# Self-attention of a fused decoder: the causal mask applied on the way out of PSUM, and a new order of the row and context loads

**Profile.** The page is one execution under the profiler, slowest core; times in us unless marked ns, Lnnn a source line. Parts: engine busy times, 40 slices in busy tenths (PEclk is TensorE's granted clock), DMA queues, the critical chain, the costliest instruction groups (busy, mean ns, idle before and its releaser), DMA issues.

```text
span 200.6 us, 4246 instructions; the slowest of 8 cores (199.4 to 200.6 us)
## 1 busy us (share of the span) xinstructions
PE 188.0 (94%) x1691; PEld 142.9 (71%) x1691; DVE 108.2 (54%) x240; ACT 115.1 (57%) x280; POOL 54.5 (27%) x58
## 2 busy tenths in 40 slices
PE   8899899889899999999998899989999998989995
PEld 8756567747565665545388899878688786769994
DVE  5267777896464765401043361369898884123421
ACT  2238697347594476555344565432877768852662
POOL 5705656710099992000011300141000000104000
PEclk9999999999999999999999999999999999999999
DMA  6999950000000699975990000299300000000000
GB/s 131 257 244 265 357 198 3 2 0 3 0 0 2 136 209 213 199 165 189 304 327 24 0 5 0 100 327 287 128 3 0 3 0 5 3 0 0 3 0 11
DMA packets 3746, 20.58 MB, mean 103 GB/s; under 512 B 561, under 2 KB 1061, under 8 KB 2703
## 3 DMA queue, kind: packets, MB, share of 16 engines
q1 hardware_dynamic: 3727, 20.32, 36.9%
HBM read 15.65 MB, written 0.06 MB: 78 GB/s over the span
## 4 chain that ended last, share of the span: by engine, by line
PE 70%; DVE 11%; DMA 7%; ACT 3%; issue 3%; POOL 2%; SPq 2%; DVEq 0%
PE ps L1042 10%; PE ps L690 7%; PE ps L1330 7%; PE ps L1321 7%; DMA arena<-in_ctx 7%; PE ps L1035 6%; PE ps L1036 5%; PE ps L1244 5%; PE ps L1230 4%; PE ps L116 3%; DVE xa_MX L822 2%; DVE xa_MP L833 2%; PE ps L521 2%; PE ps L528 2%; PE ps L656 1%
## 5 line engine op out<-in xcount | busy, mean ns | idle before, releaser
L798 ACT ACTIVATE arena<-ps 125x448 f32<-125x448 f32 x96 | 48.1, 545 | 20.8 <-PE ps L1036 12.7
L833 DVE TENSOR_REDUCE xa_MP<-ps 112x1 f32<-112x500 f32 (+1 forms) x66 | 41.2, 674 | 15.0 <-PE ps L690 14.6
L1357 ACT ACTIVATE arena<-ps,consts 128x112 f32<-128x112 f32 x64 | 17.3, 361 | 11.8 <-PE ps L1330 11.8
L184 POOL TENSOR_TENSOR ln_rstd<-ln_var,minus_half 112x1 f32<-112x1 f32 x9 | 5.1, 568 | 58.5 <-DVE ln_var L168 58.5
L1042 PE MATMUL ps<-arena,ytw 125*64 125x448 f32 x96 | 20.6, 551 | 0.0
L116 PE MATMUL ps<-minus_half 128*128 128x128 f32 x132 | 19.3, 293 | 0.9 <-POOL euler L1587 0.9
L116 PEld LDWEIGHTS ps<-minus_half 128*128 128x128 f32 x132 | 17.9, 208 | 2.2 <-issue 1.1
L1230 PE MATMUL ps<-Q,KS 128*125 128x224 f32 x96 | 18.3, 285 | 0.8 <-ACT arena L798 0.4
L1230 PEld LDWEIGHTS ps<-Q,KS 128*125 128x125 f32 x96 | 15.6, 186 | 4.7 <-issue 1.8
L1035 PE MATMUL ps<-Q,YH 128*125 128x448 f32 x48 | 18.9, 394 | 0.0
L1036 PE MATMUL ps<-QM,YLM 128*125 128x448 f32 x48 | 17.5, 365 | 0.0
(11 more groups left out here) (175 smaller groups left out, 294.8 us busy)
## 6 DMA issues: line engine op xcount, KB each, us to landing
W<-in_w SPq DMA_DIRECT2D x4, 2048.0 KB
KS<-W SPq DMA_DIRECT2D x12, 375.0 KB, 6.8
arena<-in_a SPq DMA_DIRECT2D x2, 512.0 KB, 11.0
arena<-in_a SPq DMA_DIRECT2D x1, 1024.0 KB, 6.9
arena<-in_a SPq DMA_DIRECT2D x3, 256.0 KB, 8.1
V<-in_fold SPq DMA_DIRECT2D x1, 768.0 KB, 14.8
arena<-in_ctxT SPq DMA_DIRECT2D x1, 750.0 KB, 11.8
arena<-in_ctx SPq DMA_DIRECT2D x1, 672.0 KB
```

What stands on the lines that cost most here:

```text
L798: nc.scalar.activation(K.PT[:, st % 2, i, :], K.ps[0:TT, self.SCORE_BANKS[n % len(self.SCORE_BANKS)], 0:UC], ACT.Exp, scale=self.scale).th ...
L833: nc.vector.tensor_reduce(K.xa_MP[rows, i:i + 1], K.ps[rows, self.MAX_BANKS[n % len(self.MAX_BANKS)], 0:KC], axis=AX.X, op=ALU.max).then_i ...
```

**Old kernel.**

| | before |
|---|---|
| time, median of 3 runs | 203.07 us (202.5 to 203.63) |
| span of the profiled execution (slowest of 8 cores) | 200.6 us |
| spans of the 8 cores | 199.4 to 200.6 us |
| TensorE / VectorE / ScalarE / GpSimd busy | 94% / 54% / 57% / 27% |
| granted TensorE clock | 0.999 to 1.000 on every core |
| chain that ended last, by engine | PE 70%, DVE 11%, DMA 7%, ACT 3%, POOL 2% |

**Computes.**

```python
def _mha(x, y, ..., causal):                     # 16 heads of width 32, C1 = 128
    xn, yn = _ln(x, lnx_g, lnx_b), _ln(y, lny_g, lny_b)
    q, k, v = (einsum('btc,hcd->bhtd', t, w) for t, w in ((xn, wq), (yn, wk), (yn, wv)))
    a = softmax(einsum('bhsd,bhtd->bhst', q, k) * D ** (-0.5), axis=-1)
    if causal:
        mask = (arange(t)[None, :] > arange(s)[:, None])
        a = a * mask                             # after the softmax: the sums are over all keys
    o = einsum('bhst,bhtd->bhsd', a, v).transpose(0, 2, 1, 3).reshape(...)
    x_out = x + o @ li1_w + li1_b
    h = gelu(_ln(x_out, ln3_g, ln3_b) @ li2_w + li2_b)
    return x_out + h @ li3_w + li3_b

def decoder(xx, ee):                             # xx: 56 tokens of 128; ee: context, 1500 x 64
    x = _ln(xx, ln1_g, ln1_b)
    x = x + _mha(x, x, a1..., causal=True)       # 56 keys: the part that is changed
    x = _ln(x, ln2_g, ln2_b)
    return x + _mha(x, ee, a2..., causal=False)  # normalises the context rows ee
# behind it: a mixture of 8 experts, a second cross-attention over the context, a second mixture
```

**Change tried.** The mask leaves the weights before the division: GpSimd's and VectorE's masking are gone. In its place VectorE, not ScalarE, takes the turned weights out of PSUM and multiplies them by a turned mask (constants grow from 56 to 120 columns for it). VectorE's order becomes sum 0, divide 0, sum 1, divide 1, mask 0, mask 1. One of the three background jobs of TensorE and ScalarE ahead of the turning moves behind it. The context's rows are loaded ahead of the row vectors, of which only the first is loaded early; the addition that needs it stands behind the first context mean on VectorE.

```diff
-ROWS = ["ln2_g", "ln2_b", "a1_li1_b", "a1_li3_b", "a2_li1_b", "a2_li3_b", "bo", "bg"]
+ROWS = ["a1_li1_b", "ln2_g", "ln2_b", "a1_li3_b", "a2_li1_b", "a2_li3_b", "bo", "bg"]
-CONSTS = [("ident", 128), ("mask", SQ), ("minus_block", 4), ...]
+CONSTS = [("ident", 128), ("mask_turned", 120), ("minus_block", 4), ...]
+    def pe_turn(self, pe, b):
+        pe.wait_ge(self.normed, b + 1)
+        for g in range(4 * b, 4 * b + 4):
+            last = nc.tensor.transpose(ps[:, 2 + b, 120 * (g % 4):120 * (g % 4) + 120],
+                                       self.E[0:120, 2 * g:2 * g + 2, :].rearrange("p h t -> p (h t)"),
+                                       self.K.ident[0:120, 0:120])
+        last.then_inc(self.tr_done, 1)
     def pe_values(self, pe):
-        for b in range(2):
-            ... (the same turning)
-        self.K.keep_clock(7, 3)
         pe.wait_ge(self.v_copied, 2)
         pe.wait_ge(self.tr_copied, 2)
     def act_values(self, act):
-        for b in range(2):
-            act.wait_ge(self.tr_done, b + 1)
-            nc.scalar.copy(self.AT[:, 4 * b:4 * b + 4, :], ps[:, 2 + b, 0:480].rearrange("p (g s) -> p g s", g=4)
-                           ).then_inc(self.tr_copied, 1)
         total(0)
+        divide(0)
         total(1)
-        o.then(self.apply_mask(nc.vector, 1))
-        dve.wait_ge(self.masked, 1)
-        divide(0)
         divide(1)
-    def apply_mask(self, eng, b):
-        e = self.half(b)
-        return eng.tensor_tensor(e, e, over(self.K.mask[0:120, :], 8), ALU.mult)
-    def pool_mask(self, pool):
-        pool.wait_ge(self.sum_done, 1)
-        self.apply_mask(self.K.nc.gpsimd, 0).then_inc(self.masked, 1)
+    def dve_mask(self, dve):
+        for b in range(2):
+            dve.wait_ge(self.tr_done, b + 1)
+            nc.vector.tensor_tensor(self.AT[:, 4 * b:4 * b + 4, :], ps[:, 2 + b, 0:480].rearrange("p (g s) -> p g s", g=4),
+                                    over(self.K.mask_turned, 4), ALU.mult).then_inc(self.tr_copied, 1)
 # SyncE
             sp.dma_start(ctxT, d["ctxT"]).then_inc(ctxT_loaded, 16)
-            sp.dma_start(rows[:, :, :], d["rows"]).then_inc(rows_loaded, 16)
             for r in (slice(0, 112), slice(112, TT)):
                 sp.dma_start(ctx[r, :, :], keys[r]).then_inc(ctx_loaded, 16)
+            sp.dma_start(rows[:, 0:1, :], d["rows"][:, 0:1, :]).then_inc(row_loaded, 16)
             sp.dma_start(a1[:, 3 * 512:4 * 512], d["a1"][:, 3 * 512:4 * 512]).then_inc(a1o_loaded, 16)
             sp.dma_start(fold[:, 0:3 * 512], d["fold"][:, 0:3 * 512]).then_inc(fold_loaded, 16)
+            sp.dma_start(rows[:, 1:, :], d["rows"][:, 1:, :]).then_inc(rows_loaded, 16)
 # GpSimd
-            sa.pool_mask(pool)
 # TensorE
             sa.pe_scores(pe)
-            bg.pe(pe, 3)
+            bg.pe(pe, 2)
+            sa.pe_turn(pe, 0)
             K.keep_clock(7, 2)
+            sa.pe_turn(pe, 1)
+            K.keep_clock(7, 3)
             sa.pe_values(pe)
             ...
             xl0.pe_fold(pe, range(2))
+            bg.pe(pe, 1)
             ln3a.pe(pe)
 # ScalarE
             sa.act_exp(act)
-            bg.act(act, 3)
+            bg.act(act, 2)
             sa.act_values(act)
             ...
             ff1.act(act)
-            bg.act(act, 1)
+            bg.act(act, 2)
             load_table(ACT.Exp)
 # VectorE
             sa.dve_normalise(dve, o)
-            dve.wait_ge(rows_loaded, 16)
+            sa.dve_mask(dve)
+            bg.dve_mean(dve, o, 0)
+            dve.wait_ge(row_loaded, 16)
             sa_out.dve_base(o)
-            bg.dve_mean(dve, o, 0)
             bg.dve_mean(dve, o, 1)
             ln3a.dve(dve, o, lambda: sa_out.dve_copy(o))
             bg.dve_variance(dve, o, 0)
+            dve.wait_ge(rows_loaded, 16)
             ff1_out.dve_base(o)
 # constants
-    mask = (np.arange(SQ)[None, :] > (p % 64)[:, None])
+    mask = ((p % 64)[:, None] > (np.arange(120) % 64)[None, :])
```

More of the change, by code:

```diff
@@ L51 @@
 FIRST_ROWS = ["ln1_g", "ln1_b"]
-ROWS = ["ln2_g", "ln2_b", "a1_li1_b", "a1_li3_b", "a2_li1_b", "a2_li3_b", "bo", "bg"]
-CONSTS = [("ident", 128), ("mask", SQ), ("minus_block", 4), ("own_head", PAIR), ("denominator", 128), ("key_sum", 32)]
+ROWS = ["a1_li1_b", "ln2_g", "ln2_b", "a1_li3_b", "a2_li1_b", "a2_li3_b", "bo", "bg"]
+CONSTS = [("ident", 128), ("mask_turned", 120), ("minus_block", 4), ("own_head", PAIR), ("denominator", 128), ("key_sum", 32)]
 def offsets(parts):
@@ L297, in __init__ @@
         self.sc_done, self.sub_done, self.exp_done = s("sa_scores_done"), s("sa_sub_done"), s("sa_exp_done")
-        self.sum_done, self.masked, self.normed = s("sa_sum_done"), s("sa_masked"), s("sa_normed")
+        self.sum_done, self.normed = s("sa_sum_done"), s("sa_normed")
         self.tr_done, self.tr_copied = s("sa_tr_done"), s("sa_tr_copied")
@@ L341, in pe_scores @@
                              ).then_inc(self.v_done, 1)
+    def pe_turn(self, pe, b):
+        nc, ps = self.K.nc, self.K.ps
+        pe.wait_ge(self.normed, b + 1)
[4 more added lines that the diff above has]
+        last.then_inc(self.tr_done, 1)
     def pe_values(self, pe):
         nc, ps = self.K.nc, self.K.ps
-        for b in range(2):
[L347 to L352, removed]
-        self.K.keep_clock(7, 3)
         pe.wait_ge(self.v_copied, 2)
@@ L1423, in build @@
     cols = consts[:, NCONST:]
-    K.ident, K.mask, K.minus_block, K.own_head, K.denominator, K.key_sum = (consts[:, CONST_AT[n]] for n, _ in CONSTS)
+    K.ident, K.mask_turned, K.minus_block, K.own_head, K.denominator, K.key_sum = (consts[:, CONST_AT[n]] for n, _ in CONSTS)
     col = lambda v: cols[:, VEC_AT[v]]
@@ L1488, in build @@
     a1v_loaded, a1o_loaded = s("a1v_loaded"), s("a1o_loaded")
-    rows_loaded, ks_ones, v1_ones, wo_loaded = s("rows_loaded"), s("ks_ones_filled"), s("v1_ones_filled"), s("wo_loaded")
+    row_loaded, rows_loaded, ks_ones, v1_ones, wo_loaded = s("row_loaded"), s("rows_loaded"), s("ks_ones_filled"), s("v1_ones_filled"), s("wo_loaded")
     vec_ready, m_done = s("vec_ready"), s("fold_m_done")
@@ L1838, in constants @@
     p = np.arange(128)
-    mask = (np.arange(SQ)[None, :] > (p % 64)[:, None])
+    mask = ((p % 64)[:, None] > (np.arange(120) % 64)[None, :])
     head = np.where(p % 32 < PAIR_W, p % 32 // 8, p % 32 - PAIR_W)
     source = 32 * (p // 32) + PAIR_W + np.where(p % 32 < PAIR_W, head, 0)
-    parts = {"ident": np.eye(128), "mask": mask,
+    parts = {"ident": np.eye(128), "mask_turned": mask,
              "minus_block": -(p[:, None] == np.arange(4)[None, :]).astype(np.float32),
```

**Estimate beforehand.** The prediction took the context rows' load (19.71 us) to bound the kernel, with attention just off it (19.63); 0.6 us gained, less 0.1 for constants, written 203.07 - 0.55 = 202.5 us, range 201.6 to 203.3.

**After the run.** New time over old: 0.9967, so close to no change.

| | before | after |
|---|---|---|
| time, median of 20 runs each | 202.92 us | 202.07 us |
| ratio after to before | | 0.9967, 95% interval 0.9954 to 0.9981 |
| runs, lowest to highest | 202.17 to 203.67 us | 201.88 to 202.42 us |
| spans of the 8 cores, profiled execution | 199.4 to 200.6 us | 199.8 to 200.3 us |
| profiled span, slowest core | 200.6 us (core 3) | 200.3 us (core 6) |

Two of the 20 runs before and three of the 20 after took 224 to 225 us, in those after with a granted clock of 0.82 to 0.94 on the cores of one die; only the two medians count them. The last row needs every run's eight spans; those of before come from the session of the experiments. By the ratio the change made the kernel about 0.67 us faster (0.0033 of 202.9), and it brought the runs closer to each other: the highest came down by 1.25 us, the lowest by 0.3.

A forecast was written before the change was run, and what follows sets the result against it.

The forecast's parts named there:

- the row vectors in front delay the context's rows: Load queue: behind the context's rows, the 448 KB of row vectors would let these land near 18.1 instead of 19.71 us.
- the attention becomes 0.6 us shorter: Self-attention: without VectorE's 0.62 mask, the masked evacuations end near 19.0 us, where ScalarE's copies ended at 19.63.
- the turns were to hide under them: Turning of the weights: hidden under VectorE's two masked evacuations, estimated at 0.66 us each.
- each caps the other: Context load and attention path must both move; the first mean, behind the evacuations, makes the earlier landing worth 0.6, not 1.6 us.
- the moved addition hides: VectorE, between the two context means: the addition costs about 0.3 us but hides while GpSimd centres the first batch.
- the moved background job finds slack: ScalarE, ahead of a table load: the moved job adds about 0.7 us, into slack of about that size.
- the strongest way to a slower time: Context lands hardly earlier as loads share engines; addition (0.3) and background job (0.7 us) join the chain: about 203.9 us.
- the larger constants, put at 0.1 us: Loads: the larger constants take about 0.1 us off the earlier landing and off the 0.6 us gain.

**Why the prediction was right in the time and wrong in one step.**

The forecast was 202.5 us, 0.55 less than before, most likely within half a per cent; measured was 202.07 us, ratio 0.9967 (0.9954 to 0.9981), about 0.67 us less. Times below that are counted "behind the first score matmul" are places on one core, from the matmul of self-attention that every kernel here has in the same place.

**The main cause** is the order of the loads. With the loads alone reordered, and the old masking, the kernel took 0.9960 of before (0.9939 to 0.9982), the whole gain; with the masking alone changed it took 0.9990 (0.9965 to 1.0015). In the old order the context's rows came 0.4 to 1.2 us too late for VectorE's first context mean on three of eight cores of the profiled launch. The worst of them ended 189.3 us behind its first score matmul, the cores whose rows came in time 188.4 to 188.5. A launch lasts as long as its slowest core, so a delay on one or two of the eight cores is in the launch's time.

**Right: the row vectors in front delay the context's rows.** The forecast put the landing 1.6 us earlier; in the profile of after, and with the loads alone changed, no core waits for it any more. How much earlier they land no row shows, as nothing waits for them; on the worst core of before VectorE could start the first context mean 8.39 us behind the first score matmul, and with the loads alone reordered it starts at 7.13 without a wait, so it is some 1.3 us or more against that core.

**Right in size, but it did not carry: the attention becomes 0.6 us shorter.** The matmuls of weights and values start 7.88 us behind the first score matmul instead of 8.43. VectorE's two masked copies out of PSUM cost 0.65 and 0.66 us as estimated; the turns were to hide under them, and all but 0.15 us of them do.

**Wrong: "each caps the other", so that both were needed and the 0.6 us would carry to the end.** The forecast set the landing of the context's rows (19.71 us) beside the end of ScalarE's copies (19.63) and took the attention's path to be only just off the chain. That was read from the slowest core alone, and it compared two places with different lengths of work behind them. The two paths meet at the next layer norm. From the values' matmuls to that layer norm it is 12.55 - 8.43 = 4.12 us where the attention bounds it; from the first context mean it is 13.31 - 8.39 = 4.92 where the context does. So the attention's path had 0.76 us of slack on the slowest core, not 0.08: by earlier loads alone, with the old masking in place, it could get back 13.31 - 12.55 = 0.76 us. The new masking gains 0.55 us of attention, but it puts two evacuations on VectorE ahead of the context mean, which then starts 7.65 us behind the score matmul instead of 7.13 on a core whose rows are in time. I booked that order as a limit on the gain; it is a cost of 0.52. GpSimd serves both paths in a fixed order, and the layer norm's reciprocal deviation stands behind both centrings of the context. The attention alone would now allow the layer norm at 7.88 + 4.12 = 12.00, but the context allows it at 7.65 + 4.92 = 12.57; it was measured at 12.55. That this is the same place as before the change is a coincidence of the two lengths. With the context's means and centrings cut to a twelfth, the new masking did bring its share: layer norm at 12.00, end 187.8 to 188.0 instead of 188.4 to 188.6.

That the sum came out near is partly chance: the slowest core of the profiled launch had 0.76 us to get back from the loads, and the forecast reached 0.6 by way of the attention. Two sums of the forecast are loose besides: 0.6 less 0.1 is 0.5, not 0.55, and before's 203.07 with 0.3 and 0.7 us on the chain is 204.1, not the 203.9 given for the slower outcome.

**Right: the moved addition hides.** It stands between the two means, but the second centring starts only as the first ends, and from the first mean to the layer norm it takes 4.9 us with it as without. **Right: the moved background job finds slack** on ScalarE: the copy of the transposed activations behind it, ahead of which ScalarE had idled 0.78 us, still idles 0.49 us. **Not borne out: the strongest way to a slower time**, that the context lands hardly earlier: no core waited.

**Mis-sized, if anything: the larger constants, put at 0.1 us.** They grew by 32 KB at the head of the queue, and ahead of the first score matmul nothing else differs. In one profiled launch each, VectorE's first operation on loaded data started, as a mean of the cores, at 3.95, 3.72 and 3.51 us in the three kernels with the larger constants and at 3.58, 3.46 and 3.53 in the three with the small ones; the starts scatter too much to tell. The median core's span over all the runs tells more. With the masking alone changed it is 200.05 us on the mean against 199.86 before, 0.19 more, though the cores in time end as far behind the first score matmul as before. With means and centrings cut it falls by 0.42 us from old masking to new, where the path from the first score matmul became 0.56 shorter (188.49 to 187.93 on the mean of the cores), so 0.14 is lost ahead of it. Each of these has an uncertainty of about 0.05. So the new masking seems to cost 0.1 to 0.2 us there; that the constants are the reason is not shown. No run shows that the new masking gained anything in the changed kernel: with the loads alone the median was 201.82 us against the changed kernel's 202.07, in different sessions and with overlapping ratios.

**What to carry to other kernels.**

On several cores, read the place of a change on all of them, counted from an event that the change leaves alone; the slowest core shows the late load of that launch, not what bounds the others. Such a count hides what the change costs ahead of the event, so look at the median core's span as well. A load that is late on one core costs the launch what is left of its delay beyond the slack of its path (with the old masking 0.76 us of a wait of 1.19 and nothing of a wait of 0.39; with the new masking and the old loads, where the context's path has no slack, a wait of 0.39 put the layer norm off by 0.49), so order the queue by first need, and look at the spread of the runs as well as at their median. Before work is moved onto an engine to shorten one path, list what stands behind it there: here the attention won 0.55 us, the context's first mean started 0.52 us later, and the two meet in GpSimd's queue.

**What the runs showed of the hardware.**

A tiny VectorE operation on SBUF (L571 after, L578 before: 125 x 12 times a constant) takes 0.17 us, but beside GpSimd's centring it takes 0.49 after and 0.69 on core 2 of before, and ends as the centring does: after, the first centring started at 20.66; by the trace of before one centring takes 1.47 us, so it ends at 22.13, and VectorE's scaling at 21.67 + 0.49 = 22.16. The 125 x 768 reduction beside it keeps its 0.94 us. In the run with means and centring cut to a twelfth the first centring (0.29 us) ended as the second scaling (of 125 x 1) began, which took 0.15 us like the first. The same delay is seen on core 3 of before, where the first centring ends at 20.98 + 1.47 = 22.45 and the scaling at 21.78 + 0.69 = 22.47:

```profile
20.98 3.05 POOL L583 TENSOR_TENSOR arena<-arena,bg_stat 125x768 f32<-125x768 f32 x2 [2.87 <-DVE bg_stat L578]
21.78 0.69 DVE L578 TENSOR_SCALAR bg_stat<-bg_stat 125x12 f32<-125x12 f32 x1
```

The Trainium skill ("SBUF — State Buffer", section "Who interferes with whom") names a port pair that VectorE and GpSimd share: a `tensor_scalar` in a 2-port mode blocks until the GpSimd instruction that came first has ended, while a `tensor_reduce` never contends; both agree with these rows, though no run here shows the mode of the scaling. Not every operation of GpSimd holds VectorE up: a like scaling of the variances (L586, 125 x 12) took 0.17 us in the middle of GpSimd's power operation on the same statistics (L591), on core 6 of after:

```profile
25.89 2.28 POOL L591 TENSOR_TENSOR bg_stat<-bg_stat,minus_half 125x12 f32<-125x12 f32 x1 [1.66 <-DVE bg_stat L586]
27.23 0.17 DVE L586 TENSOR_SCALAR bg_stat<-bg_stat 125x12 f32<-125x12 f32 x1
```

The delay beside the centring costs nothing here, as the second centring waits for the first anyway.

The gain from reordering one queue also agrees with the Trainium skill ("DMA: Bandwidth & Descriptors", "Queues, rings and completion order"), by which each DMA engine takes a queue's descriptors in ring order: 448 KB of row vectors moved behind the context's rows took away waits of up to 1.3 us for them.
